# Scores for the softmax maxima as pairs of 64-row matmuls in the two halves of the array

## The edit

A score matmul for the maxima takes 64 rows of the stack, four of the six products, in place of 96. It runs on the upper half of the array's rows for the first 512 keys, and on the lower half for the other 512 keys, each half writing a bank of its own. The lower half needs its operands in partitions 64 to 127, so the queue of SyncE copies 64 rows of `qst` and of half of `kst` there by DMA, and the score waits for these copies. The order of the products in the stack is changed so that the four leading ones come first. In a step one pair now stands behind probability score 1, ahead of the products with the values, and one pair behind probability score 3; before it was one matmul behind score 2 and three behind score 3.

```diff
--- before.py
+++ after.py
@@ -53,6 +53,7 @@
 QK = H + KV
 NSPLIT = 6
 KS = NSPLIT * HD
+HALF = P // 2
 VW = 32
 
 SENTINEL, TAKEN, TAKEN_LINE = -3.0e38, -3.3e38, -3.2e38
@@ -211,6 +212,8 @@
         ks = sb("ks", [P, TB, KS], BF16, where=tctx)
         qst = sb("qst", [P, 4, 2, TB * P], BF16, where=tctx)
         kst = sb("kst", [P, 2, TB * P], BF16, where=tctx)
+        qup = sb("qup", [P, 2, 2, TB * P], BF16, where=tctx)
+        kup = sb("kup", [P, 2, TB * P // 2], BF16, where=tctx)
         vst = sb("vst", [P, 2, TB, VW], where=tctx)
         pp = sb("pp", [P, 8, 512], where=tctx)
         m1 = sb("m1", [P, 2, TB], where=tctx)
@@ -1404,15 +1407,16 @@
                 u = 4 * kv + d
                 if not exists(u, UNITS):
                     return
-                j, t, hf = i // (2 * TB), i // 2 % TB, i % 2
-                if i % (2 * TB) == 0:
-                    pe.wait_ge(sem("stack_sb"), stacks_done(kv, d, j))
-                if hf == 0 and not fixed_below(16 * u + i // 2, 2):
-                    pe.wait_ge(sem("max_read"), 16 * u + (i // 2 - 1))
-                mm = pe.matmul(SB[t % 2][:, hf, :], qst[0:KS, d % 4, j, t * P:(t + 1) * P],
-                               kst[0:KS, d // 2 % 2, hf * 512:(hf + 1) * 512], start=True, stop=True)
-                if hf == 1:
-                    mm.then_inc(sem("score2"), 1)
+                j, t = i // TB, i % TB
+                if t == 0:
+                    pe.wait_ge(sem("k_up"), 16 * (2 * kv + d // 2 + 1))
+                    pe.wait_ge(sem("q_up"), 16 * (2 * u + j + 1))
+                if not fixed_below(16 * u + i, 2):
+                    pe.wait_ge(sem("max_read"), 16 * u + (i - 1))
+                pe.matmul(SB[t % 2][:, 0, :], qst[0:HALF, d % 4, j, t * P:(t + 1) * P],
+                          kst[0:HALF, d // 2 % 2, 0:512], start=True, stop=True)
+                pe.matmul(SB[t % 2][:, 1, :], qup[HALF:P, d % 2, j, t * P:(t + 1) * P],
+                          kup[HALF:P, d // 2 % 2, :], start=True, stop=True).then_inc(sem("score2"), 1)
 
             def maxima(kv, d):
                 u = 4 * kv + d
@@ -1480,8 +1484,8 @@
                         pe.matmul(ST[i % 2][:, :], kst[0:KS + 2, d // 2 % 2, kt * P:(kt + 1) * P],
                                   qst[0:KS + 2, d % 4, j, hf * 512:(hf + 1) * 512], start=True, stop=True)\
                           .then_inc(sem("score1"), 1)
-                    for n in ((), (), (0,), (1, 2, 3))[i]:
-                        score(kv, (st + 12) // TB, 4 * ((st + 12) % TB) + n)
+                    for n in ((), (0,), (), (1,))[i]:
+                        score(kv, (st + 12) // TB, 2 * ((st + 12) % TB) + n)
                 if (d := at_step(st, 11, TB)) is not None:
                     turn_out(kv, d)
                 if (d := at_step(st, -3, TB)) is not None:
@@ -1627,7 +1631,7 @@
                 if not fixed_below(n, 1):
                     pool.wait_ge(sem("stack_ps"), TURNS * (n - 1) + 3 + 2 * pair)
                 stack(qk[:, t0:t0 + TB, bass.ds(kv * REP + PAIR * pair, PAIR), :], qr,
-                      lambda i: qs[:, pair, :, :, i * HD:(i + 1) * HD], ((0, 1, 4), (2, 3), (5,)))
+                      lambda i: qs[:, pair, :, :, i * HD:(i + 1) * HD], ((0, 2, 5), (1, 3), (4,)))
                 pool.sem_inc(sem("q_stacked"), 1)
 
             def slot(kv, e):
@@ -1636,7 +1640,7 @@
                 if not fixed_below(n, 1):
                     pool.wait_ge(sem("stack_ps"), TURNS * (n - 1) + 1)
                 stack(qk[:, t0:t0 + TB, bass.ds(H + kv, 1), :].rearrange("p t h d -> p t (h d)"), kr,
-                      lambda i: ks[:, :, i * HD:(i + 1) * HD], ((0, 2, 5), (1, 3), (4,)))
+                      lambda i: ks[:, :, i * HD:(i + 1) * HD], ((0, 1, 4), (2, 3), (5,)))
                 pool.sem_inc(sem("k_stacked"), 1)
                 queries(kv, e, 0)
                 queries(kv, e, 1)
@@ -1658,18 +1662,48 @@
                 add(KV, d - 4)
 
         def att_sync(sp):
-            def unit(kv, d):
-
+            def keys_up(kv, e):
+                n = 2 * kv + e
+                sp.wait_ge(sem("stack_sb"), TURNS * n + 1)
+                if not fixed_below(n, 2):
+                    apart(sp, sem("apart_sp"))
+                    sp.wait_ge(sem("score2"), 32 * (n - 1))
+                apart(sp, sem("apart_sp"))
+                sp.dma_start(kup[HALF:P, e, :], kst[0:HALF, e, 512:1024]).then_inc(sem("k_up"), 16)
+
+            def queries_up(kv, d, j):
                 u = 4 * kv + d
+                sp.wait_ge(sem("stack_sb"), stacks_done(kv, d, j))
+                if not fixed_below(u, 2):
+                    apart(sp, sem("apart_sp"))
+                    sp.wait_ge(sem("score2"), 16 * (u - 1))
+                apart(sp, sem("apart_sp"))
+                sp.dma_start(qup[HALF:P, d % 2, j, :], qst[0:HALF, d, j, :]).then_inc(sem("q_up"), 16)
+
+            def maxima(kv, d):
+
+                u = 4 * kv + d
+                if not exists(u, UNITS):
+                    return
                 sp.wait_ge(sem("nmt_ready"), u + 1)
+                apart(sp, sem("apart_sp"))
                 for part in range(2):
-                    sp.dma_start(qst[KS + part:KS + part + 1, d, :, :].rearrange("p j (t c) -> p (j t) c", c=P),
+                    sp.dma_start(qst[KS + part:KS + part + 1, d % 4, :, :].rearrange("p j (t c) -> p (j t) c", c=P),
                                  nmt[part * PAIR * TB:(part + 1) * PAIR * TB, :]).then_inc(sem("rows_in"), 16)
-            for d in range(4):
-                unit(0, d)
+
+            def head(kv):
+                for e in range(2):
+                    keys_up(kv, e)
+                    queries_up(kv, 2 * e, 0)
+                    maxima(kv, 2 * e - 1)
+                    queries_up(kv, 2 * e, 1)
+                    queries_up(kv, 2 * e + 1, 0)
+                    maxima(kv, 2 * e)
+                    queries_up(kv, 2 * e + 1, 1)
+            head(0)
             with sp.Fori(1, KV) as kv:
-                for d in range(4):
-                    unit(kv, d)
+                head(kv)
+            maxima(KV, -1)
 
 
 
```

## What the kernel has to compute

```
H, KV, D = 32 heads, 8 key heads, 16 features per head; REP = 4
q = rope(layernorm(x) @ wq + bq);  k = rope(layernorm(x) @ wk + bk)
v = layernorm(x) @ wv + bv;        k, v repeated REP times over the heads
scores = einsum('bqhd,bkhd->bhqk', q, k) / sqrt(D)
probs  = softmax(scores, axis=-1)
x = x + einsum('bhqk,bkhd->bqhd', probs, v)
```

## Where the time went without the edit

| what | value |
|---|---|
| time, median of 3 runs | 3758.79 us (3758.33 to 3758.79) |
| the profiled execution, its span | 3759.2 us |
| PE busy in the whole span | 3533.6 us (94%) |
| softmax attention, 2800 to 3590 us of the span: PE busy | 770.13 us of 790.00 |
| the same stretch: ACT busy, DVE busy | 617.28 us, 594.42 us |
| the same stretch: granted TensorE clock | 0.99 |
| score matmuls for the maxima (L1412) | 1024, from 2788.6 to 3605.7 us |

### Its profile

How to read it: one execution, slowest core, us unless ns; L and a number is a source line. 1 busy time by engine, 2 the same in 40 slices (tenths; PEclk the granted TensorE clock), 3 DMA queues, 4 the chain that set the end, 5 groups by cost and what they waited for, 6 DMA issues and landing times.

```text
span 3759.2 us, 67446 instructions
## 1 busy us (share of the span) xinstructions
PE 3533.6 (94%) x22170; PEld 2697.4 (72%) x22170; DVE 2070.0 (55%) x3183; ACT 1481.9 (39%) x2674; POOL 953.0 (25%) x1137
## 2 busy tenths in 40 slices
PE   6899999999999999999999999968779999999976
PEld 5799999999999999999999999846553333333324
DVE  4544444444444444444444444446777777777746
ACT  2222222222222222222222222223417877777864
POOL 2222222222222222222222222213451222222204
PEclk9999999999999999999999999978879999999988
DMA  1200000000000000000000000110000000000001
GB/s 68 75 16 28 18 15 21 25 15 17 29 15 17 27 18 17 27 18 17 27 18 15 28 18 15 57 35 0 1 0 1 2 1 1 1 1 1 1 1 45
DMA packets 27276, 70.70 MB, mean 19 GB/s; under 512 B 4752, under 2 KB 9552, under 8 KB 22704
## 3 DMA queue, kind: packets, MB, share of 16 engines
q1 hardware_dynamic: 26608, 67.56, 5.3%
q10 hardware_dynamic: 576, 2.10, 0.1%
HBM read 60.99 MB, written 8.39 MB: 18 GB/s over the span
## 4 chain that ended last, share of the span: by engine, by line
PE 88%; issue 3%; DVE 3%; ACT 3%; POOL 2%; DMA 0%; DVEq 0%; ACTq 0%; POOLq 0%; SPq 0%
PE psum L629 19%; PE psum L614 19%; PE psum L687 10%; PE psum L1480 6%; PE psum L1441 6%; PE psum L390 6%; PE psum L1412 5%; PE psum L707 3%; PE psum L673 3%; PE psum L709 3%; PE psum L668 3%; PE psum L659 1%; PE psum L366 1%; PE psum L1399 1%; ACT pp L1520 1%
## 5 line engine op out<-in xcount | busy, mean ns | idle before, releaser
L1562 DVE TENSOR_REDUCE m<-psum 128x1 f32<-128x1024 f32 x512 | 603.0, 1220 | 206.5 <-PE psum L1412 206.4
L1520 ACT ACTIVATE pp<-psum 128x512 f32<-128x512 f32 x1024 | 558.5, 599 | 146.3 <-PE psum L1480 132.1
L772 ACT ACTIVATE kvt<-psum 128x512 f32<-128x512 f32 x256 | 153.5, 599 | 1077.8 <-PE psum L629 1077.8
L867 DVE SCALAR_TENSOR_TENSOR y<-gate,at 128x512 f32<-128x512 f32 x128 | 168.7, 1318 | 640.4 <-ACT at L788 640.4
L860 DVE TENSOR_TENSOR x<-psum,x 128x512 f32<-128x512 f32 x512 | 352.0, 689 | 208.3 <-PE psum L687 205.3
L629 PE MATMUL psum<-w_hi,xa_hi 128*128 128x256 f32 x2048 | 392.2, 293 | 0.0
L1480 PE MATMUL psum<-qst,kst 98*128 98x512 bf16 x1024 | 358.2, 386 | 18.9 <-ACT pp L1520 17.3
L1480 PEld LDWEIGHTS psum<-qst,kst 98*128 98x128 bf16 x1024 | 95.2, 97 | 377.6 <-ACT pp L1520 337.4
L902 POOL TENSOR_TENSOR w_lo<-w_raw,w_hi 128x512 fp32r<-128x512 f32 x131 | 169.2, 1305 | 761.2 <-ACT w_hi L742 761.2
L629 PEld LDWEIGHTS psum<-w_hi,xa_hi 128*128 128x128 f32 x2048 | 314.0, 190 | 22.1
L629 PE MATMUL psum<-w_lo,xa_hi 128*128 128x256 f32 x2048 | 327.2, 281 | 0.0
(11 more groups left out here) (239 smaller groups left out, 5988.1 us busy)
## 6 DMA issues: line engine op xcount, KB each, us to landing
w_raw<-in_w_heads SPq DMA_DIRECT2D x33, 1024.0 KB, 4.7
ow_raw<-in_ow_heads SPq DMA_DIRECT2D x32, 256.0 KB, 2.6
x<-in_x SPq DMA_DIRECT2D x4, 1024.0 KB, 14.1
dt_tab<-in_decay SPq DMA_DIRECT2D x32, 128.0 KB, 2.0
x_kept<-x SPq DMA_DIRECT2D x1, 4096.0 KB, 16.1
x_in<-x_kept SPq DMA_DIRECT2D x4, 1024.0 KB, 9.1
out_x<-x SPq DMA_DIRECT2D x2, 2048.0 KB, 7.3
stage<-in_wqkv SPq DMA_DIRECT2D x1, 1536.0 KB, 7.6
```

What stands on the lines that cost most here:

```text
L867: dve.scalar_tensor_tensor(y1[:, :], gate[:, :], 1.0, at[:, :], ALU.add, ALU.mult)\
L1520: act.activation(pp[:, 4 * (st % 2) + i, :], ST[i % 2][:, :], ACT.Exp, scale=0.25)\
L1562: dve.tensor_reduce(m1[:, i // TB, i % TB:i % TB + 1], SB[i % 2].rearrange("p h n -> p (h n)"), AX, ALU.max).then_inc(sem("max_read"), 1)
```

## A guess before measuring

The prediction took a 2.97 us TensorE-ScalarE loop as the bound. A pair inside it adds 224 steps x 0.22 to 0.30 us, +49 to +67 us, plus a few us for late copies: 3818 us, between 3775 and 3875.

## Timing with the edit

New time over old: 1.011, so slower.

The kernel with the change takes 3800.07 us (median of 4 runs, 3799.36 to 3802.2) against 3758.79 us before: a ratio of 1.011, with a 95% interval of 1.0097 to 1.0123. It is 41.3 us slower; the forecast was 59 us slower.

A forecast was written before the change was run, and what follows sets the result against it.

The forecast's parts named there:

- The loop counted as the limit, not TensorE's 94%: Softmax attention: a TensorE-ScalarE loop of 2.97 us is as long as TensorE's work, so matmuls removed behind score 3 leave waiting.
- The halves of a pair overlap: Maxima matmuls: both halves run together, removing two of four 0.22 us slots per step; without overlap, 224 x 0.43 = +96 us.
- One pair adds 0.22 to 0.30 us: Between score 1 and the products, inside the loop: 0.22 us, or somewhat more for the change between tiles; step becomes 3.2 us.
- 14 of 16 steps grow by that amount: 224 steps grow by 0.22 to 0.30 us, +49 to +67 us; in every eighth step the 0.61 us output copy hides it.
- A few us for late copies: Copies to the lower half, at most 256 KB, have about two steps to land; only a few us added for late ones.
- The strongest way to the other side: Unseen loop slack, TensorE's work alone sets the pace: step loses about 0.3 us x 256, near 3680 us; chance of faster 0.14.

## Looking back

### Why the prediction was right in its sign and its cause, and too high in its size

**Main cause.** The kernel became slower, 3800.07 us against 3758.79, because one pair of matmuls (an upper and a lower half) was put between probability score 1 and the products with the values. That stretch belongs to a loop between TensorE and ScalarE: score 1, products of the step before, score 2, exponentials of scores 2 and 3, for which the next score 1 waits. A plain step, one without transposes or copies of its own, takes this loop: 2.89 us before, 3.21 us after. With both pairs behind score 3 and all else kept, the step was 2.88 us on average and the kernel took 3748.29 us in place of 3800.07. With the older matmuls and no copies, two of them put ahead of the products gave 3.32 us and 3817.11 us. Place decides, then, and neither the pairs by themselves nor the copies.

**The loop counted as the limit, not TensorE's 94%: right.** The prediction read one turn as 2.97 us, in a step where score 2 came 0.07 us later than in a plain one. TensorE was busy for 770 of 790 us before, which looks like the limit. But its work and the loop took the same time, because the matmuls for the maxima filled the wait for the exponentials. Taking work out of that place gave only more waiting: PE busy fell by 33 us in the 790 us, while the step grew.

**The halves of a pair overlap: right.** They start 0.01 us apart. The Trainium skill, "TensorE: Matmul & The Clock Gate", Part 3, states that matmuls in different row groups start about 4 ns apart; the trace agrees, at 0.00 to 0.01 us.

**One pair adds 0.22 to 0.30 us: slightly too low.** It added 0.32 us to a plain step: one slot of 0.22 us, the distance of two pairs in a row as of two of the older matmuls, and about 0.10 us for the change between tile shapes. The Trainium skill, "TensorEngine Tiling (Array Packing)", Key Properties, says that a change of tiling mode drains the engine. The starts agree in that the change costs time, 0.32 us from a pair to a full-height score against 0.22 us from pair to pair; that a drain takes it, they don't show.

**14 of 16 steps grow by that amount: the term that was mis-sized.** The forecast excused only the steps with the copy of an output ahead of the products. Those were excused rightly: one grew by 0.07 us, the other shrank by 0.23, though most of that at the turn of the program's loop, which the forecast didn't look at. But four other steps had been longer than the loop for another reason, and there the two matmuls fewer behind score 3 gave time back. The two with output transposes behind score 3 had TensorE's own work as their limit and went from 3.40 to 3.25 us. In the two with maxima and query transposes, the query transposes had waited for ScalarE's copy of the maxima, which came behind those matmuls; they went from 3.72 to 3.78 us only. So 16 steps grew by 2.7 us, not by 14 x 0.22 to 0.30 = 3.1 to 4.2; over 256 steps that is 43 us in place of 49 to 67. The two misses offset each other in part: 14 steps with the 0.32 us measured would have been 72 us.

**A few us for late copies: right, and of no weight.** A copy of 128 KB landed in 2.2 us. TensorE waited for copies three times, 5.4 us in all, 4.4 us of it ahead of the first product with the values; that product came 3.4 us earlier than before all the same.

**The strongest way to the other side** was that TensorE's work alone sets the pace, for a time near 3680 us. The run with the older matmuls moved ahead refutes it: the same work, 57 us more. Nor does the saved work bring much in the better place: both pairs behind score 3 gave 0.34%. The plain step stays at 2.88 us, because the loop doesn't contain them; the gain comes mostly from the steps with maxima and query transposes, 3.72 to 3.40 us, where the maxima reach ScalarE sooner.

### What to carry to other kernels

When an engine is busy nearly all the time, look for a loop through another engine that is just as long before counting its saved work as saved time: add up one turn from the timeline, and ask of each moved instruction whether it now stands inside that loop. Work that fills a wait is free, and the same work inside the loop costs its full length in each turn: two older matmuls cost 0.43 us a step once they stood ahead of the products. Saved work is paid back only in the steps that something else than the loop holds longer: the engine's own work, or a result that comes behind it.

### What the runs showed of the hardware

Two 64-row matmuls of 512 columns in the upper and the lower half of the array took one slot together (0.22 us from pair to pair, at a granted clock of 0.99), but a change between them and full-height matmuls took about 0.10 us on each side, 0.32 us in place of 0.22. Pairs in a row spare that change: both pairs in one place have it twice in a step, pairs in two places more often.

Splitting the two halves of one PSUM tile over two places in the program was worse than moving both: with one of the four older matmuls ahead of the products, the next write to the bank waited for VectorE's maximum of 1.23 us, and the kernel took 3855.9 us, against 3817.11 us with two ahead.
